# Scatter tiles that wait for the group before only where keys meet, a 256 by 396 degree count, and degree gathers moved behind the scatters

**Profiler page.** The page is one execution under the profiler, slowest core; times in us unless marked ns, Lnnn a source line. Parts: engine busy times, 40 slices in busy tenths (PEclk is TensorE's granted clock), DMA queues, the critical chain, the costliest instruction groups (busy, mean ns, idle before and its releaser), DMA issues.

```text
span 1871.4 us, 25598 instructions
## 1 busy us (share of the span) xinstructions
PE 1370.5 (73%) x6464; PEld 852.9 (46%) x6464; DVE 1283.0 (69%) x4654; ACT 1181.1 (63%) x2004; POOL 1215.5 (65%) x1003
## 2 busy tenths in 40 slices
PE   2755555539998999988699978777777567677670
PEld 0123333315668555554344444444434466666660
DVE  5999999945669344444577765444455799999970
ACT  3999999959981676666577766555555444444430
POOL 6675666546666665655776721676675388888887
PEclk9986766659998999999899999899999899999995
DMA  6999999953435999999866569999999655655653
GB/s 215 369 359 344 338 348 332 303 151 54 63 57 123 307 341 317 332 306 307 224 209 203 191 245 414 389 404 405 405 403 407 194 92 89 95 92 89 96 67 32
DMA packets 197662, 454.46 MB, mean 243 GB/s; under 512 B 44772, under 2 KB 96104, under 8 KB 191292
## 3 DMA queue, kind: packets, MB, share of 16 engines
q1 hardware_dynamic: 120262, 399.85, 58.7%
q0 software_dynamic: 75264, 52.35, 19.4%
q10 hardware_dynamic: 2016, 0.92, 0.2%
HBM read 285.58 MB, written 167.43 MB: 242 GB/s over the span
## 4 chain that ended last, share of the span: by engine, by line
DMA 24%; PE 18%; DVE 18%; POOL 8%; issue 6%; ACT 2%; SPq 1%; POOLq 0%; ACTq 0%; DVEq 0%
PE psum L1049 8%; DMA work<-y_feature_major 8%; DMA out_dram<-big 7%; DMA out_dram<-big,places 7%; POOL out_dram L203 6%; PE psum L912 4%; PE psum L254 3%; DVE m_st L1220 2%; DVE work L1267 2%; DVE rows L1267 2%; DVE work L1216 2%; DVE work L1254 2%; POOL out_dram L1186 2%; DVE rows L1254 2%; PE psum L1363 1%
## 5 line engine op out<-in xcount | busy, mean ns | idle before, releaser
L203 POOL DMA_INDIRECT out_dram<-big,places x196 | 315.3, 1609 | 213.4 <-DMA out_dram<-big,places 133.9
L1186 POOL DMA_INDIRECT out_dram<-big,places x196 | 312.7, 1596 | 70.1 <-issue 54.0
L1174 POOL DMA_INDIRECT big<-out_dram,dst_i x196 | 201.7, 1029 | 190.1 <-issue 158.9
L1363 PE MATMUL psum<-work,w 128*128 128x512 f32 x392 | 202.0, 640 | 93.1 <-ACT work L1307 93.1
L478 POOL DMA_INDIRECT big<-in_x_dram,src_i x196 | 192.9, 984 | 103.1 <-issue 64.9
L684 POOL DMA_INDIRECT norm<-inv_sqrt_degree,src_i x196 | 186.9, 954 | 71.2 <-issue 64.4
L1195 DVE TENSOR_SCALAR work<-work,cols 128x1024 f32<-128x1024 f32 x98 | 74.2, 757 | 184.1 <-ACT work L1315 184.0
L953 PE MATMUL psum<-work,w 128*128 128x512 f32 x392 | 185.8, 597 | 0.2 <-ACT work L1001 0.2
L1049 PE MATMUL psum<-work,w 128*128 128x512 f32 x392 | 171.4, 600 | 14.2 <-ACT work L1039 14.2
L1307 ACT ACTIVATE work<-work,bn_t,bn_s 128x1024 f32<-128x1024 f32 x66 | 81.8, 1239 | 151.4 <-DMA work<-y_feature_major 150.3
L642 DVE BATCH_NORM_STATS2 stat<-psum 128x512 f32 (+2 forms) x202 | 127.0, 672 | 50.4 <-PE psum L1049 50.4
(11 more groups left out here) (173 smaller groups left out, 3086.7 us busy)
## 6 DMA issues: line engine op xcount, KB each, us to landing
work<-y_feature_major SPq DMA_DIRECT2D x132, 512.0 KB, 6.1
rows<-out_dram SPq DMA_DIRECT2D x98, 512.0 KB, 6.1
rows<-in_x_dram SPq DMA_DIRECT2D x98, 512.0 KB, 12.8
out_dram<-big SPq DMA_DIRECT2D x73, 528.0 KB, 14.1
y_feature_major<-work SPq DMA_DIRECT2D x66, 512.0 KB, 5.3
big<-in_x_dram SPq DMA_DIRECT2D x50, 512.0 KB, 8.2
n_x<-in_x_dram SPq DMA_DIRECT2D x48, 512.0 KB, 7.6
out_dram<-big SPq DMA_DIRECT2D x24, 1024.0 KB, 5.5
```

The lines of the kernel that those rows point to most:

```text
L203: pool.indirect_dma_start(out=table[:, :], out_offset=bass.IndirectOffsetOnAxis(ap=dest[:, t:t + 1], axis=0), in_=flat(msgs)[:, t * D:(t + ...
L1174: pool.indirect_dma_start(out=edge_rows[:, g * J + j, :], out_offset=None, in_=out[:, :], in_offset=bass.IndirectOffsetOnAxis(ap=dst_i[:, ...
L1186: pool.indirect_dma_start(out=out[:, :], out_offset=bass.IndirectOffsetOnAxis(ap=dest[:, n:n + 1], axis=0), in_=edge_rows[:, n, :], in_off ...
L1363: m = nc.tensor.matmul(psum[u % 2][:, h * BANK:(h + 1) * BANK], w2[:, :], feats[u % 2][:, h * BANK:(h + 1) * BANK], start=True, stop=True)
```

**Starting point.**

| what | value |
|---|---|
| times of three executions | 1875.65, 1877.92, 1885.02 us |
| span of the profiled execution | 1871.4 us |
| busy PE / DVE / ACT / POOL | 1370.5 / 1283.0 / 1181.1 / 1215.5 us |
| scatter-adds (196) | 315.3 us busy, 213.4 us of idle before them |
| degree gathers (196) | 186.9 us busy, 71.2 us of idle before them |
| DMA, whole span | 454.46 MB, 243 GB/s mean |

**Reference program.**

```python
h = relu(layernorm(x))
msg = h[src] + relu(edge_attr @ We + be)
agg = segment_sum(msg, dst)                      # scatter-add into 100,000 rows
h = (1 + eps) * h + agg
h = relu(batchnorm(h @ W1 + b1)); h = relu(batchnorm(h @ W2 + b2))
x = x + h
h = relu(layernorm(x))
deg = segment_sum(1, src)
dis = where(deg > 0, rsqrt(deg), 0)
out = x + segment_sum((dis[src] * dis[dst])[:, None] * h[dst], src) @ W.T + b
# inputs: dst = floor(100000 * uniform ** 2), then sorted; src is uniform
```

**Change tried.** A scatter group now issues its tiles 1 to 4 first, and they wait only for the group three before it, unless the largest key of the preceding group reaches the smallest key of these four tiles; the comparison is made once, on the chip, from the keys. Tile 0 is issued last, after the preceding group has landed. Spare rows now alternate over ten sets instead of five. The degree counts are laid out as 256 by 396 instead of 256 by 512 (low and high bits exchanged), so that they have to be turned on TensorE before they are stored; the first 15 tiles are counted ahead of the first comparison of keys. The inverse roots move from between the comparisons into the first pass (blocks 1, 4 and 7), their store to its block 19, and all degree gathers behind the last scatter.

```diff
-    QB = 9
-    QW = 1 << QB
-    HALVES = -(-(PAD + 1) // (QW * P))
+    RB = 8
+    RW = 1 << RB
+    CW = 2 * -(-(PAD + 1) // (2 * RW))
+    QW = 512
+    HALVES = RW // P
...
 def scatter(pool, g):
-    pool.wait_ge(s_pay, g + 1)
-    pool.wait_ge(s_dest, g + 1)
-    if g:
-        pool.wait_ge(s_sent[(g - 1) % 2], 16 * G1 * ((g - 1) // 2 + 1))
-        pool.sem_inc(s_landed, 1)
-    pool.sem_inc(pool_go, 1)
-    for j in members(g):
-        t = g * G1 + j
+    def add(t):
         pool.indirect_dma_start(
             out=table[:, :], out_offset=bass.IndirectOffsetOnAxis(ap=dest[:, t:t + 1], axis=0),
             in_=flat(msgs)[:, t * D:(t + 1) * D], in_offset=None, compute_op=ALU.add).then_inc(s_sent[g % 2], 16)
+    first, others = g * G1, [g * G1 + j for j in members(g)][1:]
+    before, landed = s_sent[(g - 1) % 2], 16 * G1 * ((g - 1) // 2 + 1)
+    pool.wait_ge(s_pay, g + 1)
+    pool.wait_ge(s_dest, g + 1)
+    if others:
+        if g > 2:
+            pool.wait_ge(before, pool.value_load(hold[0:1, g - 1:g], min_val=16 * G1, max_val=16 * G1 * NS))
+        elif g:
+            pool.wait_ge(before, landed)
+        pool.sem_inc(pool_go, 1)
+        for t in others:
+            add(t)
+    if g:
+        pool.wait_ge(before, landed)
+        pool.sem_inc(s_landed, 1)
+    add(first)
...
-    dve.tensor_tensor(gap[:, :].rearrange("p (g j) -> p g j", j=G1),
-                      trash[:, 0:G1].rearrange("p (a j) -> p a j", a=1).broadcast_to((P, NS, G1)),
-                      first_tiles(NS), ALU.subtract).then_inc(s_gap, 1)
+    dve.tensor_tensor(gap[:, :].rearrange("p (g j) -> p g j", j=SPARE_ROWS),
+                      trash[:, :].rearrange("p (a j) -> p a j", a=1).broadcast_to((P, NTILE // SPARE_ROWS, SPARE_ROWS)),
+                      flat(dst_k)[:, 0:NTILE].rearrange("p (g j) -> p g j", j=SPARE_ROWS), ALU.subtract).then_inc(s_gap, 1)
     dve.wait_ge(s_gap, 1)
...
+                    dve.tensor_reduce(low[:, :], first_tiles(NS)[:, :, 1:G1], mybir.AxisListType.X, ALU.min).then_inc(top_max, 1)
...
+                    dve.tensor_tensor(meets[:, 0:NS - 1], psum[3][0:1, BANK:BANK + NS - 1], meets[:, 1:NS], ALU.is_ge).then_inc(top_row, 1)
...
+                    dve.scalar_tensor_tensor(out=hold[:, 0:NS - 1], in0=meets[:, 0:NS - 1], scalar=float(16 * G1), in1=held[:, 0:NS - 1],
+                                             op0=ALU.mult, op1=ALU.add).then_inc(top_row, 1)
...
     def sync_program(sp):
         def degrees():
             sp.wait_ge(a_dis, 2)
-            for h in range(HALVES):
-                sp.dma_start(dis_tab[h * P * QW:(h + 1) * P * QW, :].rearrange("(p q) a -> p (q a)", q=QW),
-                             inv[:, h * QW:(h + 1) * QW]).then_inc(dis_ready, 16)
+            sp.dma_start(dis_tab[0:CFULL * P * RW, :].rearrange("(j c q) a -> c j (q a)", c=P, q=RW),
+                         inv[:, 0:CFULL * RW].rearrange("c (j q) -> c j q", q=RW)).then_inc(dis_ready, 16)
+            sp.dma_start(dis_tab[CFULL * P * RW:CW * RW, :].rearrange("(c q) a -> c (q a)", q=RW),
+                         inv[0:CREST, CFULL * RW:(CFULL + 1) * RW]).then_inc(dis_ready, 16)
         for g in range(PLACED + 2, NS):
-            if g == COUNTED + 2:
-                degrees()
+            if g == PLACED + 3:
+                for k in range(NBIG - XR // 2, NBIG):
+                    sp.wait_ge(n_out[k % XR], 16 * (k // XR + 1))
+                    sp.sem_inc(n_landed, 1)
             n = E - LASTS * G1 * P if g == LASTS else G1 * P
...
-        sp.wait_ge(dis_ready, 16 * HALVES)
+        sp.wait_ge(a_turned, 1)
...
+            if k == ROOTS_AT + 3 * B:
+                degrees()
...
         for g in range(EARLY, NS):
-            if g > FILL:
-                if g == FILL + 1:
-                    pool.wait_ge(dis_ready, 16 * HALVES)
-                gather_degrees(pool, EACH * (g - FILL - 1), EACH * (g - FILL))
             scatter(pool, g)
         pool.wait_ge(s_sent[(NS - 1) % 2], 16 * (G1 * ((NS - 1) // 2) + len(members(NS - 1))))
         pool.sem_inc(s_landed, 1)
-        gather_degrees(pool, EACH * (NS - FILL - 1), LIVE)
+        pool.wait_ge(dis_ready, 16 * HALVES)
+        gather_degrees(pool, 0, LIVE)
...
-            dve.tensor_scalar(half_i[0], key_i, QB, None, ALU.logical_shift_right).then_inc(a_half, 1)
-            dve.tensor_scalar(half_i[1], key_i, QW - 1, None, ALU.bitwise_and).then_inc(a_half, 1)
+            dve.tensor_scalar(half_i[0], key_i, RW - 1, None, ALU.bitwise_and).then_inc(a_half, 1)
+            dve.tensor_scalar(half_i[1], key_i, RB, None, ALU.logical_shift_right).then_inc(a_half, 1)
...
+        def counts_apart():
+            dve.wait_ge(a_copied, HALVES)
+            for h in range(HALVES):
+                lo, hi = h * CW, (h + 1) * CW
+                dve.tensor_tensor(twice[:, lo:hi - 1], upward[:, lo:hi - 1], upward[:, lo + 1:hi], ALU.subtract).then_inc(a_deg, 1)
+                dve.tensor_tensor(twice[:, hi - 1:hi], upward[:, hi - 1:hi], upward[:, lo:lo + 1], ALU.add).then_inc(a_deg, 1)
+        def at_least_one():
+            dve.wait_ge(a_out, 2)
+            dve.tensor_scalar(root, inv, 1.0, None, ALU.max).then_inc(a_rt, 1)
         def inverse_roots():
-            dve.wait_ge(a_used, LIVE)
-            for h in range(HALVES):
-                lo, hi = h * QW, (h + 1) * QW
-                dve.tensor_copy(inv[:, lo:hi], deg_p[:, lo:hi]).then_inc(a_deg, 1)
-                dve.wait_ge(a_deg, 3 * h + 1)
-                dve.tensor_tensor(twice[:, lo:hi - 1], inv[:, lo:hi - 1], inv[:, lo + 1:hi], ALU.subtract).then_inc(a_deg, 1)
-                dve.tensor_tensor(twice[:, hi - 1:hi], inv[:, hi - 1:hi], inv[:, lo:lo + 1], ALU.add).then_inc(a_deg, 1)
-            dve.wait_ge(a_deg, 3 * HALVES)
-            dve.tensor_scalar(inv, twice, 0.5, 1.0, ALU.mult, ALU.max).then_inc(a_deg, 1)
-            dve.wait_ge(a_rt, 1)
-            dve.reciprocal(inv, inv).then_inc(a_dis, 1)
+            dve.wait_ge(a_rt, 2)
+            dve.reciprocal(root, root).then_inc(a_dis, 1)
             dve.wait_ge(a_dis, 1)
-            dve.scalar_tensor_tensor(out=inv, in0=twice, scalar=0.0, in1=inv, op0=ALU.is_gt, op1=ALU.mult).then_inc(a_dis, 1)
...
+        dve.memset(inv[:, CFULL * RW:(CFULL + 1) * RW], 0.0).then_inc(a_clear, 1)
+        split_keys()
+        for n in counted(PLACED):
+            one_hots(n)
         for g in range(PLACED, NS):
             compare(dve, g, same, keyT)
             place(dve, g)
-            if g == PLACED:
-                split_keys()
-            for n in counted(g):
-                one_hots(n)
-            if g == COUNTED:
-                inverse_roots()
+            if g > PLACED:
+                for n in counted(g):
+                    one_hots(n)
+            if g == COUNTED + 2:
+                counts_apart()
...
-                    m = nc.tensor.matmul(deg_p[:, h * QW:(h + 1) * QW], hot_r[t % (2 * G1)][:, h * P:(h + 1) * P],
+                    m = nc.tensor.matmul(deg_p[:, h * BANK:h * BANK + CW], hot_r[t % (2 * G1)][:, h * P:(h + 1) * P],
...
+        for n in counted(PLACED):
+            counts(n)
         for g in range(PLACED, NS):
             sums(pe, g, same, tot_p[g % 2], 2)
-            for n in counted(g):
-                counts(n)
+            if g > PLACED:
+                for n in counted(g):
+                    counts(n)
+            if g == COUNTED + 3:
+                pe.wait_ge(a_deg, 2 * HALVES)
+                for j in range(CFULL + 1):
+                    n = min(P, CW - j * P)
+                    for h in range(HALVES):
+                        m = nc.tensor.transpose(psum[2][0:n, j * RW + h * P:j * RW + (h + 1) * P], twice[:, h * CW + j * P:h * CW + j * P + n], ident[:, :])
+                m.then_inc(a_turned, 1)
...
-        pe.wait_ge(a_dis, 2)
+        pe.wait_ge(top_row, 9)
+        pe.wait_ge(a_out, 2)
...
-                act.activation(step_c[t % (2 * G1)], iota_f[:, :], ACT.Sign, bias=half_f[1][:, t:t + 1], scale=-1.0).then_inc(a_step, 1)
+                act.activation(step_c[t % (2 * G1)], iota_f[:, 0:CW], ACT.Sign, bias=half_f[1][:, t:t + 1], scale=-1.0).then_inc(a_step, 1)
...
-        for k in range(NBIG - XR // 2, NBIG):
-            act.wait_ge(n_out[k % XR], 16 * (k // XR + 1))
-            act.sem_inc(n_landed, 1)
...
             if g == COUNTED:
-                act.wait_ge(a_deg, 3 * HALVES + 1)
-                act.activation(inv, inv, ACT.Sqrt).then_inc(a_rt, 1)
+                act.wait_ge(a_used, LIVE)
+                for h in range(HALVES):
+                    act.activation(upward[:, h * CW:(h + 1) * CW], deg_p[:, h * BANK:h * BANK + CW], ACT.Copy).then_inc(a_copied, 1)
+            if g == COUNTED + 3:
+                act.wait_ge(a_turned, 1)
+                act.wait_ge(a_clear, 1)
+                act.activation(inv[:, 0:CFULL * RW], psum[2][:, 0:CFULL * RW], ACT.Copy, scale=0.5).then_inc(a_out, 1)
```

(100 more changed lines are left out.)

4 lines of the change are left out of this document (2 added, 2 removed).

**After the run.** The kernel now needs 2.4% less time.

The changed kernel takes 1831.73 us (median; 1831.28 to 1832.29) against 1879.93 us for the kernel before beside it: a ratio of 0.9756 with a 95% interval of 0.973 to 0.9782. The profiled span (from the first to the last instruction) falls from 1871.4 to 1829.6 us, by 41.8 us; the profiled execution of the kernel before was one of its shorter ones.

The account below looks back on a forecast made before the run. The prediction took the start of the first pass, set by counting and comparing, as what counts, with the scatters' gain mostly hidden. Its sum was 1878 - 27 - 8 - 2, about 1842 us, range 1814 to 1863 us.

Parts of the forecast that it names:

- The first pass starts 27 us earlier: Counting and comparing before the first pass: moved inverse roots and narrower sign steps together start the pass some 27 us earlier.
- about 14 us for the inverse roots: ScalarE before the first pass: the roots leave the chain that held it idle for 16.2 us; about 14 us come back.
- 13 us for the narrower sign steps: Degree counts before the first pass: 396 columns instead of 512 save about 1 us in each of 13 groups.
- The earlier start enters the sum in full: Start of the first pass: all 27 us of earlier start were subtracted from the kernel's 1878 us.
- The landing hides behind the next four issues: GpSimd's scatters: a group takes 9.5 to 10.5 us instead of 15.3 us, and no keys meet.
- The scatters end near 760 us: GpSimd's scatters: with faster groups they end about 100 us earlier, near 760 us.
- The pass is mostly not waiting for scatters: First pass: it runs behind the scattered rows until its last blocks, so the scatters' gain of about 100 us is hidden.
- 8 out of TensorE's waits for rows and 2 at the last scatter: First pass: 8 of 52.6 us of waits for rows come back, and the last wait for a scatter adds 2 us.
- A block of the pass takes 2.83 us: First pass: pace from its opening at 614 us to the copy at 872 us, counted as its 92nd block.
- the two rivals: First pass: contention slows blocks to 3.1 us, ending at 1878 us; or 2.6 us blocks throughout give about 1825 us.
- The strongest way to the other side: First pass: tighter scatters contend with row loads, 2.83 to 3.1 us a block; 27 us given back, 1878 us, unchanged.
- The degree gathers end near 1010 us: Degree gathers moved behind the last scatter: they end near 1010 us, before anything needs them.

**Why the prediction was right on the time and wrong in some of its steps.**

The main cause is that two chains of nearly equal length ran side by side, and the change shortened both. One is the counting and comparing that ends in the start of the first pass; the other is the scatters that release the pass's rows. Each was also shortened without the other. In both of these kernels, as in the changed one, the degree gathers stand behind the last scatter. The starts and the last copies are those of the profiled executions, and each ratio is to executions of the kernel before made beside that kernel:

| kernel | first pass starts | its last copy | time | ratio |
|---|---|---|---|---|
| before | 614.35 us | 892.77 us | 1879.93 us | |
| new scatter rule alone | 614.56 us | 883.15 us | 1863.03 us | 0.9922 (0.9898 to 0.9945) |
| early start alone, old scatter rule | 580.66 us | 889.98 us | 1870.29 us | 0.997 (0.9942 to 0.9998) |
| both | 576.82 us | 848.45 us | 1831.73 us | 0.9756 (0.973 to 0.9782) |

Either part alone leaves the last copy within 10 us of where it was; both together bring it 44.3 us forward. By the ratios the new rule alone gains about 15 us (10 to 19), the early start alone about 6 (0 to 11), and both about 46 (41 to 51). The 25 us beyond the sum of the two come from having both.

- *The time, 1842 us with a range of 1814 to 1863.* Measured 1831.73 us. The direction and the range held; the sum had a gain of 36 us and the measured one is 48. That it came this near is in part luck: a term of 19 us was missing, and two others were too high.
- *The first pass starts 27 us earlier.* This is the step that was mis-sized: it started 37.5 us earlier, at 576.82 us. A term was missing. The edit takes the waits for the last three stores of the first stage off ScalarE, which had idled 21.52 us there before its first sign step; the page before shows 21.5 us of idle time beside the sign steps. With only these waits put back, the pass started 19.2 us later and the kernel took 1844.96 us. The prediction's sum has no term for them.
- *Of it, about 14 us for the inverse roots.* With the roots put back between the comparisons the pass started 15.6 us later, so this term held. The 6.55 us reciprocal now runs inside the pass.
- *And 13 us for the narrower sign steps.* Too high: with 512 columns again the pass started 8.4 us later. A group of counts fell from 9.86 to 9.15 us and not by a whole microsecond. With 512 columns ScalarE and TensorE were both busy nearly all the time (79.6 and 79.9 of 80 us); with 396, ScalarE waited 0.6 to 0.8 us a group for TensorE, and TensorE for VectorE's comparison. The three put-backs add to 43.2 us, more than the 37.5 us of the whole, so they do not simply add; no run puts back two of them, so why is not shown.
- *The earlier start enters the sum in full.* Not quite in the profiles: with the start 19.2, 15.6 and 8.4 us later, the span grew by 13.7, 9.1 and 5.1 us, because the stages behind the pass took 3.3 to 3.8 us less there, and in the first two the pass 2.3 and 2.8 us less. The runs do not show why.
- *The landing hides behind the next four issues, so that a group takes 9.5 to 10.5 us.* Right: 9.3 to 10.1 us while the pass runs, with 0.3 to 0.75 us of wait where 3.5 to 7.9 us stand under the old rule. From the fourth group on, and but for the last, no wait for landed scatters is longer than that, so nothing shows keys that met.
- *The scatters end near 760 us, about 100 us earlier.* The last was issued at 728 us, 146 us earlier. The step looked at groups beside the pass; between 440 and 570 us, ahead of it, groups also fell, from 11.7 to 13.8 us to 9.3 to 11.4 us.
- *The pass is mostly not waiting for scatters, so their large gain is hidden, 10 us in all.* Right for the kernel before, where the row loads waited 8.6 us for scatters: the scatter part alone shortened the pass by 9.8 us, from 278.4 to 268.6 us. It does not hold beside an early start: with the old rule and the early start, the scatters become the pass's limit after 41 blocks (2.75 us a block, then 3.62 us), its row loads wait 68.7 us for scatters instead of 0.6 us, and the last copy comes only 2.8 us earlier than before the change. A gain that is hidden alone was the condition of the other one.
- *Of these 10 us, 8 out of TensorE's waits for rows and 2 at the last scatter.* In the whole change the pass is 6.8 us shorter, but these waits stayed at 52.1 us (52.6 before). SyncE's loads wait only 0.6 us for scatters there, so what is left does not come from the waiting rule; the runs do not separate it further.
- *A block of the pass takes 2.83 us.* The copy at 872.27 us was counted as the 92nd and is the 91st; the pace before is 2.87 us. The sum does not use it, only the two rivals do.
- *The strongest way to the other side, contention that slows the pass to 3.1 us a block.* It did not come: 2.80 us a block over the whole pass (271.6 us for 97 steps), against 2.87 us before.
- *The degree gathers end near 1010 us, before anything needs them.* The last was issued at 985.5 us, ahead of the third pass that starts after 1041 us. Moving them brought the scatters little by itself: while the pass runs, a group under the old rule took 15.1 us in the mean without the two gathers and 16.1 us with them, though the two take about 2.6 us. Without them the wait for landing was longer, 6.0 us in the mean instead of 4.3.

**What to carry to other kernels.**

Where two chains meet in one consumer, ask for each what the time would be if the other were gone; a slack that looks hidden is spent as soon as the first chain gets shorter, and a change to one of them can measure near zero while the pair is worth far more than the sum. Before a sum of busy times is made, list every semaphore wait that an edit moves from one engine's program to another's: a wait that an engine keeps only to pass a count on holds up all the work behind it in program order. When a work item is made narrower, price the whole round of engines that it runs in: here one engine's share fell by 1.45 us a group and the group by 0.71 us.

**What the runs showed of the hardware.**

The issue of a 128-row scatter-add takes GpSimd 1.55 us and 0.30 us of gap. How long it takes to land differs by stretch. In the kernel with the old scatter rule the median from issue to landing is 3.3 us (3.2 to 5.1) from 420 to 560 us, before the first pass, and 7.1 us (4.1 to 8.6) from 580 to 880 us, while the pass loads and stores. The Trainium skill, "DMA: Bandwidth & Descriptors", section "Anatomy of one DMA — SWDGE (gpsimd) path", puts about 2.0 us of fixed cost on a transfer that GpSimd issues, most of it waiting for the confirmation that the write has landed. The trace agrees that landing and not issue is the larger part, and its times are longer than 2.0 us; it does not split them into movement and confirmation. A wait on each group before the next one is issued pays 6.0 us in the mean beside the pass (108.5 us in 18 waits); with four tiles issued in between, 0.3 to 0.75 us are left.

Where SyncE's row loads wait for scatters, the profile shows the wait in SyncE's DMA queue: 68.7 us with the old rule and the early start, ahead of the stores that come behind the loads in program order. The same section of the Trainium skill says that DMA engines do not wait on semaphores, and that such a wait happens on the issuing sequencer before dispatch. This trace agrees with it.
